# First attention: maxima scores in 64x32 tiles, with two transposed scores between the two pairs of a step

### What does this kernel compute?

```python
attn = jnp.einsum('bhnd,bhmd->bhnm', q, k) * scale     # 16 heads of 16, 2048 tokens
attn = jax.nn.softmax(attn, axis=-1)
out = jnp.einsum('bhnm,bhmd->bhnd', attn, v)
...
x = _layernorm(x + _L0_attn_ref(...))
x = _layernorm(x + _L0_ffn_ref(...))
x = _layernorm(x + _L1_attn_ref(...))
x = _layernorm(x + _L1_ffn_ref(...))
```

### What does the change do?

Each item's two products (64 rows, 128 columns) become eight (64 rows, 32 columns), and the first item of a step goes between score 0 and score 1. The first item's place changes in the steps alone; the 42 items ahead of them get the new tiles too.

```diff
-                for e in range(2):
-                    rows, h = slice(HALF * e, HALF * e + HALF), p + 2 * e
-                    ins = nc.tensor.matmul(bank[:, e, :], QS[u % 4][rows, h, t * P:(t + 1) * P], KS[pair % 2][rows, h, chunk * BLK:(chunk + 1) * BLK],
-                                           start=True, stop=True, tile_position=(HALF * e, 0))
+                for k in range(0, P, DP):
+                    for e in range(2):
+                        rows, h = slice(HALF * e, HALF * e + HALF), p + 2 * e
+                        ins = nc.tensor.matmul(bank[k:k + DP, e, :], QS[u % 4][rows, h, t * P + k:t * P + k + DP],
+                                               KS[pair % 2][rows, h, chunk * BLK:(chunk + 1) * BLK],
+                                               start=True, stop=True, tile_position=(HALF * e, k), skip_group_check=True)
                 ins.then_inc(item_ready, 1)
...
             for s in range(NS):
-                for h in range(3):
-                    score(s, h)
-                for item in stream[s * per_step:(s + 1) * per_step]:
+                items = stream[s * per_step:(s + 1) * per_step]
+                score(s, 0)
+                for item in items[:1]:
+                    do_item(item)
+                score(s, 1)
+                score(s, 2)
+                for item in items[1:]:
                     do_item(item)
                 score(s, 3)
```

### What did one profiled run look like?

One profiled execution on the slowest core, in us unless ns is written; L12 is line 12 of the kernel. 1 busy time (PEld: TensorE's weight loads), 2 busy tenths in 40 slices (PEclk: granted clock), 3 DMA queues, 4 the chain that ended last, 5 costly groups with the idle time before them and its releaser, 6 DMA issues. The chain is left out here.

```text
span 3397.1 us, 66260 instructions
## 1 busy us (share of the span) xinstructions
PE 3050.7 (90%) x25426; PEld 1342.3 (40%) x25426; DVE 2604.2 (77%) x5080; ACT 2317.7 (68%) x4177; POOL 224.2 (7%) x661
## 2 busy tenths in 40 slices
PE   9669999999999999997993798989888989888988
PEld 6413333333333333325772444444444443434343
DVE  7688999999999999954772877776767676868445
ACT  3237888888888888884551576767676767676755
POOL 0220000000000000004652000000000000000000
PEclk9879999999999999999996899999999999999999
DMA  5520101010101010000336978888888888877321
GB/s 188 168 78 11 42 11 42 11 43 12 43 12 42 11 42 11 6 2 7 106 119 194 313 262 286 273 261 273 262 264 277 279 270 267 274 262 265 116 77 38
DMA packets 340346, 468.78 MB, mean 138 GB/s; under 512 B 28256, under 2 KB 314944, under 8 KB 337472
## 3 DMA queue, kind: packets, MB, share of 16 engines
q1 hardware_dynamic: 339456, 462.97, 41.8%
q10 hardware_dynamic: 576, 1.57, 0.2%
HBM read 249.18 MB, written 214.70 MB: 137 GB/s over the span
## 5 line engine op out<-in xcount | busy, mean ns | idle before, releaser
L573 DVE TENSOR_REDUCE b_MX<-b_pS 128x2 f32<-128x1024 f32 x1024 | 1204.9, 1221 | 132.9 <-PE b_pS L462 122.6
L556 ACT ACTIVATE b_PT<-b_pST 128x512 f32<-128x512 f32 x2048 | 1064.6, 602 | 221.7 <-PE b_pST L491 221.6
L491 PE MATMUL b_pST<-b_QS,b_KS 98*32 98x512 bf16 (+1 forms) x8192 | 629.5, 383 | 7.9 <-ACT b_PT L556 7.1
L1002 DVE TENSOR_REDUCE f_MX<-f_pS 128x1 f32<-128x512 f32 (+3 forms) x896 | 473.5, 584 | 104.3 <-PE f_pS L872 102.2
L965 ACT ACTIVATE f_PT<-f_pST 128x768 f32<-128x768 f32 (+3 forms) x480 | 339.9, 717 | 309.0 <-PE f_pST L910 305.9
L504 PE MATMUL b_pO<-b_PT,b_V 128*32 128x512 f32 x4096 | 531.6, 595 | 0.2 <-ACT b_PT L556 0.2
L491 PEld LDWEIGHTS b_pST<-b_QS,b_KS 98*32 98x32 bf16 (+1 forms) x8192 | 218.1, 95 | 535.4 <-ACT b_PT L556 391.9
L968 ACT ACTIVATE f_PT<-f_pST 128x1024 f32<-128x1024 f32 (+2 forms) x448 | 370.8, 865 | 82.8 <-PE f_pST L898 81.4
L462 PE MATMUL b_pS<-b_KS,b_QS 64*128 64x512 bf16 x2048 | 367.1, 394 | 62.8 <-DVE b_MX L573 30.7
L1008 DVE CUSTOM_DVE_ANT_0 f_BD<-f_pS,f_BD 128x384 f32<-128x384 f32 (+2 forms) x512 | 256.2, 529 | 143.0 <-PE f_pS L878 124.2
L872 PE MATMUL f_pS<-f_KS,f_QS 96*128 96x512 bf16 (+3 forms) x896 | 280.2, 355 | 55.3 <-DVE f_RB L998 29.1
(11 more groups left out here) (184 smaller groups left out, 2755.1 us busy)
## 6 DMA issues: line engine op xcount, KB each, us to landing
f_BD<-RS SPq DMA_DIRECT2D x128, 768.0 KB, 5.3
PS<-f_BD SPq DMA_DIRECT2D x112, 768.0 KB, 5.8
RS<-f_RB SPq DMA_DIRECT2D x128, 512.0 KB, 6.2
f_REL<-PS SPq DMA_DIRECT2D x128, 512.0 KB, 8.6
QKS<-a_PARTS SPq DMA_DIRECT2D x32, 384.0 KB, 4.4
b_QS<-QKS SPq DMA_DIRECT2D x384, 32.0 KB, 2.1
QKS<-m_PARTS SPq DMA_DIRECT2D x32, 384.0 KB, 4.4
f_QS<-QKS SPq DMA_DIRECT2D x192, 64.0 KB, 5.4
```

What stands on the lines that cost most here:

```text
L491: ins = nc.tensor.matmul(bank[k:k + DP, :], KS[u // UNITS % 2][rows, h, j * P + k:j * P + k + DP], QS[u % 4][rows, h, :], start=True, stop ...
L556: nc.scalar.activation(PT[s % PTS][:, h, :], pST[n % ST_BANKS][:, :], ACT.Exp).then_inc(st_taken, 1)
L573: nc.vector.tensor_reduce(part, pS[n % S_TILES][:, :, :], AX_X, ALU.max).then_inc(item_taken, 1)
L1002: nc.vector.tensor_reduce(MX[g % 2][:, h, 3 - cc:4 - cc], bank[:, 0:width], AX_X, ALU.max).then_inc(item_taken, 1)
```

### How fast was the old version?

| | |
|---|---|
| median of 3 runs | 3399.0 us (3394.78 to 3399.6) |
| the profiled execution | 3398.88 us, span 3397.1 us |
| TensorE (PE) busy | 3050.7 us, 90% |
| VectorE (DVE) busy | 2604.2 us, 77% |
| ScalarE (ACT) busy | 2317.7 us, 68% |
| first attention, its steady part, 300 to 1250 us | PE 932.55, DVE 878.43, ACT 789.21 us busy of 950 |

### What was expected?

TensorE, at about 2.64 us a step, was to bound the first attention instead of VectorE at 2.39. Two more changes (0.21) less waits (0.15) gave +0.06 us over 491 steps, +29 us: 3427 us, range 3345 to 3448.

### What happened to the run time?

New time over old: 1.0161, so slower.

| | before | after |
|---|---|---|
| median | 3399.3 us (3394.78 to 3403.19) | 3452.39 us (3449.2 to 3454.82) |
| ratio | 1 | 1.0161, 95% interval 1.0145 to 1.0177 |
| profiled execution, its span | 3397.1 us | 3449.7 us |
| first attention, from its first transposed score to its last | 1335.60 us | 1390.70 us |

The account below looks back on a forecast made before the run.

Parts of the forecast that it names:

- That equal columns do not spare the change of rows: First attention's steps: going between 128 and 64 rows still drains TensorE at equal columns, 0.10 us each time.
- That two more changes cost 0.21 us: First attention's steps: four changes of tile shape instead of two add 0.20 to 0.22 us a step on TensorE.
- The 0.12 on entering and 0.10 on leaving: TensorE's step before the change: us lost going from scores into the two pairs, and from the pairs back to scores.
- That the 0.15 us a step in which the second pair waited for VectorE go: First attention's steps: parting the pairs by 0.43 us of scores gives VectorE time, removing about 0.15 us of waiting.
- That the net is 0.21 - 0.15 = +0.06 us a step, +29 us: First attention: added changes less removed waits, +0.06 us over the 491 steps that hold pairs, +29 us.
- the eight products of 64x32 at up to 0.02 a pair: Pairs in the first attention: eight small products in place of two may add up to 0.02 us a pair.
- its step of 2.64 us: First attention after the change: TensorE's predicted time for one step, about 2.64 us.
- the forecast 29: Whole predicted slowdown: +0.06 us over the 491 steps that hold pairs, +29 us.
- That TensorE, with 2.64 us, would set the step, and no longer VectorE: First attention's steps after the change: TensorE at about 2.64 us sets the pace, VectorE having 2.39 us of work.
- a step's share of a unit's transposes, some 0.05: First attention before the change: about 0.05 us of each step goes to a unit's transposes, beyond TensorE's 2.38.
- the 2.58 to which it was to be compared: First attention before the change: a step takes 2.58 us, from about 368 steps in 950 us.
- The rival: First attention: changes of rows at equal columns cost nothing, step about 2.45 us, 3335 us; faster by over 0.2% given 0.26.

### Why was the prediction too low by half?

The main cause of the slowdown, stated outright: TensorE loses about 0.1 us each time it goes between products of 98 or 128 rows (the transposed scores) and products of 64 rows (a pair, the products of one item of maxima scores). Parting the two pairs of a step by scores 1 and 2 makes four such changes a step instead of two. The two more cost 0.22 us a step; about 0.15 us of waits came back for it, and the tiles of 64x32 cost 0.036, which leaves about 0.11 us in each of 491 steps. With the parting alone, the pairs in their old form, the kernel took 3440.77 us against 3398.55. With the order of the change and pairs of four products of 64 rows it took 3440.12, and with 96 rows in their place 3302.3.

- *That equal columns do not spare the change of rows.* Right. The prediction took it from two products of the last stage, 128 and then 64 rows at 128 columns, that start 0.31 us apart where streaming takes 0.21. In the first attention, at 32 columns, a score starts a 64-row pair after 0.33 us and a score of its own rows after 0.22. The Trainium skill, "TensorEngine Tiling (Array Packing)", Key Properties, says that a change of tiling mode, not only of tile, drains TensorE. The trace agrees, with 0.09 to 0.11 us for each.
- *That two more changes cost 0.21 us.* Right within 0.01: with the parting alone a step without a wait went from 2.38 to 2.60 us. That is 0.22 us. (The 0.12 on entering and 0.10 on leaving, from which the prediction came to it too, do not follow from its own 0.21 for a group: 0.76 - 0.63 is 0.13, and 0.53 - 0.42 is 0.11.)
- *That the 0.15 us a step in which the second pair waited for VectorE go.* Right. With the parting alone the stretch of the steps grew by 1373.1 - 1335.6 = 37.5 us, 0.076 in each of 491 steps. Changes of rows took 0.22 of each, so 0.22 - 0.076 = 0.14 was given back. The steps themselves say the same: between 300 and 1250 us those without transposes took 2.53 us on average before, 0.15 more than the 2.38 of a step without a wait. After the change they all take 2.63 to 2.67 us; before, they lay between 2.37 and 2.89.
- *That the net is 0.21 - 0.15 = +0.06 us a step, +29 us.* Wrong: this is the step that failed. The stretch grew by 55.1 us, 0.112 a step. The prediction had sized the eight products of 64x32 at up to 0.02 a pair, 0.04 a step, and had them in its step of 2.64 us, but its net left them out. They cost about what it had said: 2.63 us a step against 2.60 with two products a pair. The stretch of the steps took 1390.7 - 1373.1 = 17.6 us more than with the parting alone, 0.036 a step; the whole kernel took 3452.39 - 3440.77 = 12 us more, and with the tiles alone in the old order 13 us more than before. With them the sum is 0.22 + 0.036 - 0.15 = 0.106 us, 52 us in 491 steps. So of the 24 us between the forecast 29 and the measured 53 the term left out is 12 to 18, and the 0.01 by which the changes of rows were sized too low is about 5.
- *That TensorE, with 2.64 us, would set the step, and no longer VectorE.* Right on the step itself, which took 2.63 us; but a step's share of a unit's transposes, some 0.05, comes on top of it, and the 2.58 to which it was to be compared holds that share already. Set side by side, 2.69 and 2.58 give the 0.11 that was measured; the prediction had both numbers and did not hold its net against them. (From 300 to 1250 us VectorE's 770 instructions after the change are 352 steps, 2.70 us each.)
- *The rival, that with equal columns a change of rows costs nothing and the time is 3335 us.* Its premise is wrong, at 0.1 us a change. What is left without such changes it also sized a little high: with pairs of 96 rows the kernel took 3302.3 us. VectorE was busy for 927.75 of 950 us there, and its 873 instructions are 399 steps of 2.38 us, where the rival had 2.45: the transposes did not add to VectorE's pace. That kernel makes half of the products of a pair, though, so it is no version of this one.

### What carries over to other kernels?

Count in a repeated step how often TensorE goes between products of 64 rows and products of more (96 to 128 here), and keep products of one kind together: here each change took 0.1 us, half of what a group of four products takes. An order that spares one engine's wait can pay for it with such changes, so price both before moving anything: 0.15 us was won and 0.22 lost. And when a net is added up from terms that are named, hold it against the difference of the two totals.

### What did the runs show of the hardware?

Not every change in the number of rows used costs: groups of 96, 98 and 128 rows follow each other at 0.22 to 0.23 us, and 64 next to 98 or 128 takes 0.32 to 0.34. Where between 64 and 96 rows the border lies, no run here shows. Weights are loaded ahead in the one case and not in the other: those of a pair of 96 rows load at 801.26 us and their product starts at 801.48, those of a pair of 64 rows load at 803.63, with their product. Four products of 64x32 in one row half take the same 0.32 to 0.33 to their follower as two of 64x128 in both (0.32). Eight in both halves take 0.34, so the count of products costs little: about 0.02 us for six more. The Trainium skill, "TensorE: Matmul & The Clock Gate", Measured speedup vs the span model, gives about 4 ns for each further tile; six tiles would be an estimated 0.024 us, and the trace agrees, with 0.02.
